# Top-p attention: marks in their own buffer, logits requested before the count, unrolled tiles, a branch for ties, a shorter fine search

### What is the reference?

```python
logits = q @ k.T                      # 4096 x 4096, keys of 64
probs = softmax(logits)
idx = argsort(-probs); sp = probs[idx]; cs = cumsum(sp)
keep_sorted = cs - sp < 0.9           # the smallest set that holds 0.9, ties in order of index
A = probs * mask
A = A / max(A.sum(-1), 1e-12)
Xa = A @ Xa
```

### What does the change do?

Marks go to a new buffer `marked` instead of the logit buffer, and the semaphore that released that buffer is gone. On TensorE the logits of tile t+2 are queued ahead of the count of tile t. The hardware loops over tiles are replaced by Python loops. Group maxima are interleaved from the first round of the search on, and the last six (twelve in step two) are left to the end. In step one the search for ties and the marking move behind a second branch; without ties, one masked multiplication is left. The fine search starts from the result of the coarse one and takes 14 rounds in place of 44. `sel` (128 KB) is loaded in the three stages that use it, not at the start.

```diff
-FINE = 44
+COARSE = 14
+FINE = 14
...
     def finely():
-        chain.step(dve.memset(r["TRIAL"], 0.5))
-        chain.step(dve.memset(r["STEP"], 0.5))
+        chain.step(dve.tensor_scalar(r["STEP"], r["TRIAL"], 2.0 * WIDTH / 2 ** COARSE, None, ALU.mult))
...
+    AHEAD = GROUPS // 32
+    LEFT = 6 * AHEAD
...
+        marked = st.sb("marked", [P, N])
...
-            def tiles(eng, each):
-                with eng.Fori(0, NT // 2 - 1) as i:
-                    for s in range(2):
-                        each(i * 2 + s, s, False)
-                for s in range(2):
-                    each(NT - 2 + s, s, True)
+            def tiles(each):
+                for t in range(NT):
+                    each(t, t % 2, t + 2 >= NT)
...
             def _(pe):
                 def each(t, s, end):
-                    count_all(t, s)
                     if not end:
                         logits(t + 2, s)
+                    count_all(t, s)
                     weigh(t, s)
...
             def _(act):
                 def copies(t, s):
-                    act.wait_ge(logit_free, t + 1)
...
                 def search(t, s, finding):
                     def between(n):
-                        if finding is None or n < UNAIDED:
-                            return None
-                        if n == UNAIDED:
-                            logits_there(t + 1)
-                        return some(finding, AHEAD)
+                        return some(finding, AHEAD, found) if finding is not None else None
+                    if finding is not None:
+                        logits_there(t + 1)
...
-                    chain.step(dve.scalar_tensor_tensor(same, cexps[s], r["EDGE"], cexps[s], ALU.is_equal, ALU.mult,
-                                                        accum_out=r["MASS"]))
-                    chain.step(dve.tensor_copy(crun[:, 0:1], r["OVER"]))
-                    chain.step(dve.tensor_tensor_scan(crun[:, 1:CAND + 1], same, same, r["OVER"], ALU.add, ALU.max))
-                    chain.step(dve.scalar_tensor_tensor(cscr[:, :], before, r["NEED"], same, ALU.is_lt, ALU.mult))
-                    for n in range(SEGS):
-                        last = dve.max(keep[:, n, :], cscr[:, n * CSEG:(n + 1) * CSEG])
+                    if failed is None:
+                        chain.step(dve.scalar_tensor_tensor(cscr[:, :], cexps[s], r["EDGE"], cexps[s],
+                                                            ALU.is_ge, ALU.mult, accum_out=r["MASS"]))
+                        chain.step(dve.tensor_scalar(flags[:, 2:3], r["MASS"], r["EDGE"], r["NEED"],
+                                                     ALU.subtract, ALU.is_ge))
+                    else:
+                        kept_ties(r, s)
...
                 def settle(t, s):
-                    k, g = prob[s][:, :], logit[s][:, :]
+                    k, g = prob[s][:, :], marked[:, :]
...
+                    def ties():
+                        tied_rows(dve, chain, r, k, g, run)
+
+                    def no_ties():
+                        chain.step(dve.scalar_tensor_tensor(k, k, r["EDGE"], k, ALU.is_ge, ALU.mult,
+                                                            accum_out=r["KEPT"]))
+
+                    def edge_known():
+                        dve.sem_inc(round_step, 5 * FINE)
+                        chain.branches(fails > 0, ties, no_ties, passed)
-                    chain.branches(fails > cap, whole, candidates, passed)
+                    if failed is None:
+                        chain.branches(fails > N - 1, whole, edge_known, passed)
+                    else:
+                        chain.branches(fails > P, whole, candidates, passed)
                     dve.sem_inc(kept_ready, 1)
-                    dve.sem_inc(logit_free, 1)
```

More of the change, by code:

```diff
@@ L456, in find_edge, with tied_rows @@
     chain.step(dve.scalar_tensor_tensor(scratch, value, r["EDGE"], value, ALU.is_gt, ALU.mult, accum_out=r["OVER"]))
+def tied_rows(dve, chain, r, k, g, run):
+    at = run[:, 1:N + 1]
+    chain.step(dve.tensor_scalar(g, k, r["EDGE"], 2.0 ** 60, ALU.subtract, ALU.mult))
+    chain.step(dve.tensor_scalar(at, g, 0.0, r["EDGE"], ALU.is_equal, ALU.mult))
+    chain.step(dve.tensor_copy(run[:, 0:1], r["OVER"]))
+    chain.step(dve.tensor_tensor_scan(at, at, at, r["OVER"], ALU.add, ALU.max))
+    chain.step(dve.scalar_tensor_tensor(g, run[:, 0:N], r["NEED"], g, ALU.subtract, ALU.is_lt))
+    chain.step(dve.scalar_tensor_tensor(k, g, 1.0, k, ALU.mult, ALU.mult, accum_out=r["KEPT"]))
 def whole_rows(dve, chain, rounds, turn, r, k, g, run, eights, flag, need_i, passed, round_step):
     scratch = run[:, 0:N]
-    bisect(dve, chain, r, k, scratch, 14, passed)
+    bisect(dve, chain, r, k, scratch, COARSE, passed)
     find_edge(dve, chain, r, k, scratch, eights, r["SUM"], passed)
@@ L495, in edge_found, with top_p_attention @@
         dve.sem_inc(round_step, 5 * FINE)
[L496 to L502, removed]
+        tied_rows(dve, chain, r, k, g, run)
     chain.branches(of[0] + of[1] + of[2] + of[3] > 7, finely, edge_found, passed)
-def top_p_attention(nc, name, qT, kT, xa, out, ident, chunk, coarse, cap, failed):
+def top_p_attention(nc, name, qT, kT, xa, out, ident, chunk, coarse, failed):
     GROUPS = N // chunk
@@ L526, in top_p_attention @@
     SEG, CSEG = N // SEGS, CAND // SEGS
-    UNAIDED = 4
-    AHEAD = 2
+    AHEAD = GROUPS // 32
+    LEFT = 6 * AHEAD
+    MANY = float(N)
     with Stage(nc, name) as st:
@@ L540, in top_p_attention @@
         cscr = st.sb("cscr", [P, CAND])
-        equal = st.sb("equal", [P, CAND])
-        crun = st.sb("crun", [P, CAND + 1])
+        crun, equal = run[:, 0:CAND + 1], run[:, 2 * CAND:3 * CAND]
         keep = st.sb("keep", [P, SEGS, TOP])
@@ L569, in top_p_attention @@
         round_step = st.sem("round_step")
-        logit_free = st.sem("logit_free")
         passed = st.sem("passed")
         with nc.Block() as block:
-            def tiles(eng, each):
-                with eng.Fori(0, NT // 2 - 1) as i:
-                    for s in range(2):
-                        each(i * 2 + s, s, False)
-                for s in range(2):
-                    each(NT - 2 + s, s, True)
+            def tiles(each):
+                for t in range(NT):
+                    each(t, t % 2, t + 2 >= NT)
             @block.gpsimd
             def _(pool):
[L584 to L588, removed]
+                for t in range(NT):
+                    if t >= 2:
+                        pool.wait_ge(q_used, t - 1)
+                    pool.tensor_copy(q[t % 2][:, :], qT[:, t * P:(t + 1) * P]).then_inc(q_ready, 1)
             @block.tensor
@@ L640, in _ @@
                 logits(1, 1)
-                tiles(pe, each)
+                tiles(each)
             @block.scalar
@@ L664, in turn @@
                                        ACT.Copy).then_inc(turned_taken, 1)
-                act.sem_inc(logit_free, 2)
                 act.sem_inc(acc_ready, 1)
@@ L678, in _ @@
                     exps(t, t)
-                tiles(act, each)
+                tiles(each)
             @block.vector
@@ L694, in logits_there, with some @@
                     dve.sem_inc(passed, 1)
-                def some(finding, n):
+                def some(finding, n, found):
                     def issue():
                         for _ in range(n):
-                            if next(finding, None) is None:
-                                break
+                            if found[0] + LEFT < GROUPS:
+                                next(finding)
+                                found[0] += 1
                     return issue
@@ L716, in search @@
                     r = row[s]
+                    found = [0]
                     def between(n):
-                        if finding is None or n < UNAIDED:
-                            return None
-                        if n == UNAIDED:
-                            logits_there(t + 1)
-                        return some(finding, AHEAD)
+                        return some(finding, AHEAD, found) if finding is not None else None
+                    if finding is not None:
+                        logits_there(t + 1)
                     dve.wait_ge(exp_ready, t + 1)
@@ L727, in search, with kept_ties @@
                     find_edge(dve, chain, r, cexps[s], cscr[:, :], eights, r["ALL"], passed)
-                    same, before = equal[:, :], crun[:, 0:CAND]
+                    if failed is None:
[5 more added lines that the diff above has]
+                        kept_ties(r, s)
+                    chain.step(dve.tensor_scalar(flags[:, 0:1], r["MASS"], r["NEED"], None, ALU.is_lt))
+                    chain.step(dve.tensor_reduce(flags[:, 1:2], cexp[s][:, :, TOP - 1], axis=AX.X, op=ALU.max))
+                    chain.step(dve.scalar_tensor_tensor(r["FAIL"], flags[:, 1:2], r["EDGE"], flags[:, 0:1],
+                                                        ALU.is_ge, ALU.max))
```

(69 more changed lines are left out.)

### Where does the old version spend its time?

How to read it: one execution, slowest core, us unless ns; L and a number is a source line. 1 busy time by engine, 2 the same in 40 slices (tenths; PEclk the granted TensorE clock), 3 DMA queues, 4 the chain that set the end, 5 groups by cost and what they waited for, 6 DMA issues and landing times. The chain is left out here.

```text
span 9551.0 us, 73248 instructions
## 1 busy us (share of the span) xinstructions
PE 6370.4 (67%) x20922; PEld 3087.6 (32%) x20922; DVE 5023.7 (53%) x12020; ACT 2046.6 (21%) x2367; POOL 91.5 (1%) x150
## 2 busy tenths in 40 slices
PE   0099666666555555510495699799763986989988
PEld 0044344444333333310342122333321333534443
DVE  3400577777588888878407911444128887140022
ACT  2200233332222222200000055222022332100023
POOL 0000000000000000000000000000000000000000
PEclk9999666666666666655696799899875777889979
DMA  9767000000000000000250000000600000007600
GB/s 336 276 242 281 1 1 1 1 1 1 1 1 1 1 1 1 1 0 0 79 213 20 0 1 1 19 0 0 250 34 0 0 0 10 0 41 271 260 0 9
DMA packets 103275, 562.23 MB, mean 59 GB/s; under 512 B 7465, under 2 KB 9275, under 8 KB 77116
## 3 DMA queue, kind: packets, MB, share of 16 engines
q1 hardware_dynamic: 100580, 552.48, 15.6%
q10 hardware_dynamic: 2280, 5.74, 0.2%
HBM read 556.10 MB, written 2.10 MB: 58 GB/s over the span
## 5 line engine op out<-in xcount | busy, mean ns | idle before, releaser
L597 PE MATMUL b0a_lg<-b0q_kT,b0a_q 64*128 64x512 f32 x1024 | 917.0, 1074 | 454.4 <-ACT b0a_logit L649 449.4
L346 PE MATMUL b0g_bank<-b0g_slot,b0f_xf 128*128 128x512 f32 x1024 | 448.6, 599 | 478.6 <-DMA b0g_slot<-in_adj_t 472.3
L597 PEld LDWEIGHTS b0a_lg<-b0q_kT,b0a_q 64*128 64x128 f32 x1024 | 319.1, 326 | 962.6 <-ACT b0a_logit L649 543.8
L624 PE MATMUL b0a_acc<-b_xa,b0a_probT 128*128 128x128 f32 x4096 | 606.1, 299 | 0.0
L690 DVE MAX8 b0a_cand<-b0a_logit 128x8 f32<-128x64 f32 (+1 forms) x3072 | 582.8, 238 | 36.4 <-ACT b0a_logit L649 28.9
L436 DVE SCALAR_TENSOR_TENSOR b0a_cscr<-b0a_cexp,b0a_small 128x512 f32<-128x512 f32 (+1 forms) x832 | 515.8, 620 | 145.5 <-ACT b0a_logit L649 129.2
L624 PEld LDWEIGHTS b0a_acc<-b_xa,b0a_probT 128*128 128x128 f32 x4096 | 559.7, 212 | 15.3 <-ACT b0a_probT L663 15.3
L605 PE MATMUL b0a_acc<-b0a_ones,b0a_count 128*1 128x1 f32 x128 | 12.1, 164 | 722.0 <-DVEq L749 722.0
L649 ACT ACTIVATE b0a_logit<-b0a_lg 128x1024 f32<-128x1024 f32 x256 | 255.6, 1023 | 869.8 <-DVEq L778 505.9
L346 PEld LDWEIGHTS b0g_bank<-b0g_slot,b0f_xf 128*128 128x128 f32 x1024 | 195.1, 192 | 730.6 <-DMA b0g_slot<-in_adj_t 472.5
L612 PE MATMUL b0a_tr<-net_ident,b0a_prob 128*128 128x128 f32 x2048 | 373.1, 322 | 70.8 <-DVEq L777 49.9
(11 more groups left out here) (607 smaller groups left out, 10013.4 us busy)
## 6 DMA issues: line engine op xcount, KB each, us to landing
b0g_slot<-in_adj_t SPq DMA_DIRECT2D x64, 2048.0 KB, 8.5
rs_a<-in_adj_n SPq DMA_DIRECT2D x32, 2048.0 KB, 19.5
rs_b<-in_adj_t SPq DMA_DIRECT2D x32, 2048.0 KB, 21.1
g1a_slot<-in_adj_t SPq DMA_DIRECT2D x32, 2048.0 KB, 8.5
g2g_slot<-in_adj_t SPq DMA_DIRECT2D x32, 2048.0 KB, 8.4
g3a_slot<-in_adj_n SPq DMA_DIRECT2D x32, 2048.0 KB, 8.4
g3c_slot<-in_adj_t SPq DMA_DIRECT2D x32, 2048.0 KB, 8.6
net_x<-in_x SPq DMA_DIRECT2D x2, 2048.0 KB
```

The lines of the kernel that those rows point to most:

```text
L346: last = pe.matmul(bank[b][:, :], a[:, q * JT + t, :], slot[q][:, t, :], start=q == 0 and t == 0, stop=q == NQ - 1 and t == JT - 1)
L597: last = pe.matmul(lg[:, c // 2 % 2, c % 2 * CH:(c % 2 + 1) * CH], q[s][:, :], kT[:, c * CH:(c + 1) * CH], start=True, stop=True)
L624: last = pe.matmul(acc[s], probT[:, n * P:(n + 1) * P], xa[:, n, :], start=n == 0, stop=n == NT - 1)
```

### How fast was the old version?

| what | before |
|---|---|
| time, median of 3 | 9530.75 us |
| profiled execution: its own time / span | 9552.74 us / 9551.0 us |
| VectorE busy over the span | 5023.7 us (53%) |
| first search begins, step one / step two | 1061.05 us / 2500.37 us |
| last output scaled in step two | 4098.93 us |
| VectorE busy share, 2700 to 3100 us (step two) | 0.82 |
| TensorE busy share and granted clock, same stretch | 0.55, 0.62 to 0.64 |
| one round of the fine search over the failed rows, start to start | 5.71 us |

### Did it help?

The edit hardly moved the run time (+0.29%).

The changed kernel took 9569.12 us (median of 20 runs, 9523.02 to 9588.15) against 9535.13 us before (20 runs, 9517.24 to 9558.85): a ratio of 1.0029, with a 95% interval of 1.0018 to 1.004. The interval lies above 1: it is slower, by 34 us going by the medians. The profiled executions show the same: spans of 9551.0 us before and 9582.6 us after.

A forecast was written before the change was run, and what follows sets the result against it. VectorE was taken to set the pace in both attention steps, so its work and waits count nearly in full: 780 + 80 added less 625 removed gives 235 us slower, 9770 us, range 9660 to 9870.

The forecast's parts named there:

- the place of the count in TensorE's queue: Both attention steps: settling waits for exponential, one copy and two logit halves, about 13 us later in 30 tiles each, 780 us.
- The shorter fine search: Fine search of the failed rows: 30 rounds fewer at 5.7 us a round, 171 us removed.
- The marking and the tie search of step one: Attention step one, VectorE: marking loses 153 of 306.6 us; tie search to settling loses 2.5 us a tile, 80 us.
- wait for logits: VectorE's wait inside the search in the attention steps, claimed to go entirely: 129 us removed.
- pause at the loop's return: VectorE's pause where the hardware loop over tiles returns, claimed to go entirely: 91 us removed.
- the second branch and the maxima left to the end: VectorE, second branch in step one and maxima left to the end: may cost 80 us more, an estimate.
- The way I had named to the other side: TensorE runs the last logit halves at twice the pace, 3.6 us, branches cost nothing more: about 9470 us; faster 0.08.

### Why was the prediction right on the cause and wrong on the size?

I had forecast 9770 us, 235 us slower, with a range from 9660 to 9870 us. The kernel took 9569 us, 34 us slower (ratio 1.0029, interval 1.0018 to 1.004). I had given 0.87 to a loss of over 0.3% and 0.05 to a change within 0.3%; the ratio lies at that border, and its interval covers both sides.

- **The main cause is the place of the count in TensorE's queue.** The change queues the logits of tile t+2 ahead of the count of failed rows of tile t. The last two halves of those logits cannot start before ScalarE has exponentiated tile t+1, and VectorE must have the count before it settles tile t. It stood 779 us for it, 13 us a tile in 60 tiles. I had priced this at 780 us, from the exponential (3.69 us), one copy (about 1 us) and two halves at the slow pace (7.19 us); each was found as priced. With nothing but the count put back ahead of the logits the kernel took 8981.87 us, 587 us less than the changed kernel and 5.7% less than the kernel before. There VectorE stood 210 us for logits at the start of its searches, so the 779 us are not all won back.
- **The shorter fine search gave what was forecast.** I had counted 30 rounds of 5.7 us, 171 us; the search of the failed rows took 222.6 us against 394.5 us, 172 us less.
- **The marking and the tie search of step one gave what was forecast**: 4.90 us and 2.53 us a tile, against 4.8 us (153 us over 32 tiles) and 2.5 us.
- **The step that failed is the size of the other terms of VectorE's work.** For all of a tile but the wait for the count I had 453 us removed (marking 153, tie search 80, wait for logits 129, pause at the loop's return 91) and 80 us added for the second branch and the maxima left to the end, 373 us net. The timelines give 13.5 us a tile in step one and 4.3 us in step two, about 552 us over 62 tiles. Three terms make the difference of 179 us:
  - The second branch was to cost time. In fact the pause from the cast to the first masked operation got shorter, from 2.72 us to 2.06 us with two branches and to 1.63 us with one: 54 us less in all. The loops had made that pause longer: with them alone taken out of the kernel before, it fell to 1.78 and 1.65 us. Of 64 such pauses 30 were of 3.6 to 3.9 us before, and 6 of 3.4 us and more in the changed kernel. I had taken the pause of before as a price of the branch that stays.
  - I had counted the rounds of the search as shorter by the wait for logits alone, 129 us. They became 5.16 us shorter in step one and 2.25 us in step two, 230 us. Of the other 101 us, 82 us lie in step one, where the gaps between the search's operations hold one maximum in place of two and six maxima fewer are taken there, and 18 us in step two, where the gaps still hold two but take eight fewer. The maxima that are now taken after the search give back 41 us in step one (1.31 us a tile) and 32 us in step two (1.04 us a tile). So the trade gains 41 us in step one and loses 14 us in step two; I had put the whole of it down as a loss, within the 80 us added. This is read from the timelines; no run changed the maxima alone.
  - The small rest, some 17 us, lies mostly in the stretch from the masked product to the next search, which lost 105 us where I had counted the 91 us of pauses at the loop's return.
- **The wait for logits was covered, not removed.** I had counted its 129 us as gone. With the count first it is 210 us; in the changed kernel the wait for the count stands in its place, as TensorE makes the logits ahead of the count.
- **779 less 171 less 552 gives 56 us; the spans differ by 31.6 us.** Of the other 24 us, 8 lie ahead of the first search and some 10 behind the graph part of block 0, where `sel` is now loaded in three places; the rest lies in the first and last tiles. I do not explain them. The first search began anywhere from 1042.2 to 1061.1 us in the profiles of five kernels, and at 1042.2 us with the loops alone taken out, though nothing ahead of it had changed against the 1061.1 us of before.
- **The range was too narrow for a difference of two large terms.** Against the 780 us I had set 625 us, 545 us after the additions; it came to 723 us (171 and 552). An error of a third in that sum takes most of the 235 us away, and that the sign still came out right owes something to luck. The way I had named to the other side, the last halves at twice the pace, did not occur: they ran at the granted clock of 0.50, as they did before.

How the maxima fit between the operations of the search can be seen in the rounds of step one. A round of the kernel before, with two maxima in each gap, and the start of the next round:

```profile
2035.76 0.47 DVE L436 SCALAR_TENSOR_TENSOR b0a_cscr<-b0a_cexp,b0a_small 128x256 f32<-128x256 f32 x1
...
2036.15 0.49 DVE L690 MAX8 b0a_cand<-b0a_logit 128x8 f32<-128x128 f32 x2
...
2036.67 0.48 DVE L690 MAX8 b0a_cand<-b0a_logit 128x8 f32<-128x128 f32 x2
...
2037.12 0.48 DVE L690 MAX8 b0a_cand<-b0a_logit 128x8 f32<-128x128 f32 x2
2037.52 0.47 DVE L436 SCALAR_TENSOR_TENSOR b0a_cscr<-b0a_cexp,b0a_small 128x256 f32<-128x256 f32 x1
```

And a round of the changed kernel, with one maximum in each gap:

```profile
2005.98 0.49 DVE L437 SCALAR_TENSOR_TENSOR b0a_cscr<-b0a_cexp,b0a_small 128x256 f32<-128x256 f32 x1
...
2006.39 0.29 DVE L690 MAX8 b0a_cand<-b0a_logit 128x8 f32<-128x128 f32 x1
...
2006.71 0.29 DVE L690 MAX8 b0a_cand<-b0a_logit 128x8 f32<-128x128 f32 x1
...
2006.97 0.29 DVE L690 MAX8 b0a_cand<-b0a_logit 128x8 f32<-128x128 f32 x1
2007.17 0.47 DVE L437 SCALAR_TENSOR_TENSOR b0a_cscr<-b0a_cexp,b0a_small 128x256 f32<-128x256 f32 x1
```

The round with six maxima takes 1.76 us and the round with three 1.19 us, against 0.97 us with none (the rounds that start at 2044.00 and 2044.97 us in the kernel before). Three maxima cost 0.22 us together, 0.07 us each; six cost 0.79 us, 0.13 us each. So the second maximum in a gap pushes the next operation back by more than the first one does, which takes 0.29 us and costs 0.07 us.

### What carries over to other kernels?

Before an instruction is moved ahead of another in an engine's queue, follow what its last part waits for. If that chain leads back to the engine that needs the instruction now behind it, the two run one after the other in each turn: here VectorE's row maximum, ScalarE's exponential and copy, TensorE's last halves, and only then the count that VectorE stands for. Work made early is worth nothing while its last part hangs on the same release; here half of the logits early gained no time that the runs show. And where a change sets two large terms against each other, the range has to be as wide as the errors of both, and each pause that the profile calls "issue" has to be asked what makes it before it is carried over to new code.

### What did the runs show of the hardware?

Hardware loops cost VectorE more than their return. In the kernel before, each return was a pause of about 3.3 us (91.5 us in 28), and the pause at the branch inside was 2.5 us in the mean (160.2 us in 64). Without the loops, and with nothing else changed, the first was gone and the second was 1.6 us (104.6 us in 65).

That mean hides two kinds of pause. In the kernel before, 30 of the 64 pauses at the branch, one in each pair of tiles, took 3.6 to 3.9 us, and the other 34 took 1.4 to 1.8 us. The first operation behind the branch in two neighbouring tiles of the kernel before:

```profile
2014.63 0.09 DVE L768 MATCH_VALUE_LOAD b0a_logit<-b0a_keep,b0a_prob 128x8 f32 x1 [3.85 <-issue]
...
2055.78 0.09 DVE L768 MATCH_VALUE_LOAD b0a_logit<-b0a_keep,b0a_prob 128x8 f32 x1 [1.42 <-issue]
```

The page of the kernel before lists a DMA queue q14 of the kind "instruction". In the trace, an 8 KB transfer of that queue starts in each of the 30 long pauses and in each of the 28 pauses at the loop's return, and in none of the 34 short ones. The last column, GB/s, shows it in these two pauses:

```profile
2010.80:2014.60 3.80, 3.80 (x6) 1.34 (x5) 0.00 (x0) 3.80 (x3) 0.00 (x0) 0.50 0.01 2
2054.40:2055.70 1.30, 1.30 (x3) 0.43 (x2) 0.00 (x0) 1.30 (x3) 0.00 (x0) 0.50 0.00 0
```

With the loops alone taken out, 8 pauses at the branch are longer than 2 us (up to 3.8), in the changed kernel 6 (up to 4.0), each again with such a transfer in it. So straight code did not shorten every pause by a little: it made the long ones rare.

The Trainium skill says in "Runtime: NRT & Kernel Launch", section "Instruction fetch mechanics", that instructions are fetched ahead in sequence and that a taken branch to code outside of the fetched window waits for a transfer; it names this as a reason to unroll. The transfers of the instruction queue in the long pauses, of 2.3 to 4.0 us, at the loop's return and at a branch that skips a long body, agree with it; the trace does not say which engine such a transfer serves.
